# A two-layer conditioned FFN with routed experts: the front rebuilt with scaled columns, per-profile 136-column tables and routing sums kept in PSUM

### What is the reference?

```python
# layer 0, per batch: c = amp**dt * cos(freq*dt), s = amp**dt * sin(freq*dt)
out0 = c * x0 - s * x1
out1 = s * x0 + c * x1                       # x0, x1: even and odd features
x = x + tanh(rotated @ weight @ aux_weight1 @ aux_weight2 + bias)
# layer 1, per batch with p = profile_ids[b]
z = relu(x @ down_w[p] + down_b[p])
y = x + z @ up_w[p] + up_b[p]
n = (y - mean(y)) * rsqrt(var(y) + 1e-5) * ln_g[p] + ln_b[p]
e = argmax(n @ Wr.T + br)                    # per token
x = x + relu(n @ W1[e].T + b1[e]) @ W2[e].T + b2[e]
```

### What was edited?

Rotation: groups 0 and 1 keep the rotation matrices. Groups 2 to 7 multiply the columns of x by rows of cosines and sines (two VectorE operations of 128x512) and let TensorE add three products with the fused weight and its negative. The wave rows are made by a transpose, written to DRAM, and loaded back as broadcasts. x + tanh moves from GpSimd to VectorE.

Adapter, norm and router: centring and the router's weights are folded into tables of 136 columns per profile (128 features and 8 logits), made once at the start. One pair of matmuls per batch then gives the centred rows and the raw logits with tokens on the partitions. ScalarE takes the variance with Square and a sum; VectorE scales and shifts rows and logits in one piece. The transposes to and from the norm, bn_stats, and the separate router matmul are gone. The up bias is added on ScalarE, and only the down weights are loaded per batch.

Routing: counts stay in one PSUM bank and are never reset, areas included. The stages stand one after the other, two groups deep, where five groups were in flight. Tiles are all written out, with 12 buffers for rows and results; a tile's residual and result share a buffer, and the store reads its token numbers from the row itself.

```diff
-            def rotate(g):
-                pe.wait_ge(s_rot, GB * (g + 1))
-                for i in range(GB):
-                    op = nc.tensor.matmul(ps_h[:, i * P:(i + 1) * P], u[:, g % 2, i * P:(i + 1) * P],
-                                          rot[:, g % 2, i, :], start=True, stop=True)
+            def turned(g):
+                pe.wait_ge(s_m, 2 * (g - TURNED + 1))
+                pe.wait_ge(s_tanh, g)
+                nc.tensor.matmul(ps_h[:, :], wp[:, :], xc[:, g % 2, :], start=True, stop=False)
+                nc.tensor.matmul(into[:, :, 0], wp_neg[:, :], split[:, :, 1], start=False, stop=False)
+                nc.tensor.matmul(into[:, :, 1], wp[:, :], split[:, :, 0], start=False, stop=True).then_inc(s_h, 1)
...
+            def scaled(g, wave):
+                nc.vector.tensor_tensor((xc, xs)[wave][:, g % 2, :].rearrange("p (f two) -> p f two", two=2),
+                                        x1T[:, g, :].rearrange("p (f two) -> p f two", two=2),
+                                        tab[:, g - TURNED, wave, :].unsqueeze(2).broadcast_to((P, GB * PAIRS, 2)),
+                                        ALU.mult).then_inc(s_m, 1)
...
+            def centred(g, profiles):
+                for i in range(GB):
+                    nc.tensor.matmul(y_at(g, i, 0, YW), x1b[:, g % 2, i * P:(i + 1) * P], plane(xmap, profiles[i]),
+                                     start=(i % 2 == 0), stop=False, skip_group_check=True)
+            def up(g, profiles):
+                for i in range(GB):
+                    op = nc.tensor.matmul(y_at(g, i, 0, YW), zT[:, g % 2, i * P:(i + 1) * P],
+                                          plane(zmap, profiles[i]), start=False, stop=True, skip_group_check=True)
...
+            def variance(g):
+                for i in range(GB):
+                    op = nc.scalar.activation(square[:, i, :], y_at(g, i, 0, P), ACT.Square, scale=float(P) ** -0.5,
+                                              accum_out=var[:, g % 2, i:i + 1])
...
+            def normalise(g, i, p):
+                nc.vector.scalar_tensor_tensor(out=payload[:, b, XN:PW], in0=y_at(g, i, 0, YW),
+                                               scalar=rstd[:, g % 2, i:i + 1],
+                                               in1=plane(rowtab[:, :, 0, :], p),
+                                               op0=ALU.mult, op1=ALU.mult).then_inc(s_norm, 1)
+            def shift(g, i, p):
+                nc.vector.tensor_tensor(payload[:, b, XN:PW], payload[:, b, XN:PW],
+                                        plane(rowtab[:, :, 1, :], p), ALU.add).then_inc(s_xn, 1)
...
# TensorE, per turn of the front
+            for t in range(2, GROUPS):
+                down(t - 1)
+                rows_x1(t - 1)
+                turned(t)
+                profiles = loaded(PE, prof_s, (t - 1) * GB, PROFILES - 1, GB)
+                centred(t - 1, profiles)
+                up(t - 1, profiles)
+                prefix(t - 2)
...
# VectorE, per turn of the front
+                scaled(t + 1, 0)
+                scaled(t + 1, 1)
+                normalised(t - 2)
+                pick(t - 2, 0)
+                pick(t - 2, 1)
+                pick(t - 2, 2)
+                pick(t - 2, 3)
+                add_x(t)
+                pick(t - 2, 4)
+                find_slot(t - 2, 0)
+                find_slot(t - 2, 1)
...
# TensorE, the expert tiles
-            tiles_between(1, SOON // 3)
-            pe.wait_ge(s_experts, 1)
-            tiles_between(SOON // 3, TILES // 3 - 1)
+            for t in range(2, TILES):
+                if t == SOON:
+                    pe.wait_ge(s_experts, 1)
+                if t + 1 < TILES:
+                    hidden(t + 1)
+                if t + 2 < TILES:
+                    turn_tile(t + 2)
+                output(t)
```

More of the change, by code:

```diff
@@ L177, in adaln_moe @@
         d_small = sem("d_small")
+        d_pall = sem("d_pall")
+        d_waves = sem("d_waves")
         d_x = [sem(f"d_x{g}") for g in range(GROUPS)]
+        d_tab = [sem(f"d_tab{g}") for g in range(GROUPS)]
         d_cond = [sem(f"d_cond{g}") for g in range(GROUPS)]
@@ L184, in adaln_moe @@
         d_dummy = sem("d_dummy")
[L185 to L186 removed]
+        d_rows = [sem(f"d_rows{k}") for k in range(SLOTS)]
+        d_res = [sem(f"d_res{k}") for k in range(SLOTS)]
         s_const = sem("s_const")
+        s_areas = sem("s_areas")
         s_t1 = sem("s_t1")
@@ L261, in cols, with plane @@
             return slice(b % GB * P, b % GB * P + P)
[L263 to L268, removed]
+        def plane(table, e):
+            return table[:, bass.ds(e, 1), :].rearrange("p a c -> p (a c)")
         @block.sync
@@ new lines, in _ @@
+            load_x(0)
+            load_x(1)
+            sp.wait_ge(d_prof, 16)
+            load_cond(0)
+            load_x(2)
+            load_cond(1)
+            load_x(3)
+            sp.wait_ge(d_waves, 16)
+            load_tab(2)
+            load_cond(2)
+            load_tab(3)
+            load_x(4)
+            load_cond(3)
+            load_tab(4)
+            load_x(5)
+            load_tab(5)
+            load_x(6)
+            load_tab(6)
+            load_cond(4)
+            load_x(7)
@@ L294, in _ @@
             sp.wait_ge(s_tiles, 1)
-            starts = loaded(SP, tile_r, 0, DUMMY)
+            starts = loaded(SP, tile_r, 0, DUMMY, 3)
             sp.wait_ge(d_scatter, 16 * SOONER * GB)
[L297 to L326, removed]
+            for t in range(0, SOON, 3):
+                if t:
+                    starts = loaded(SP, tile_r, t, DUMMY, 3)
+                for k in range(3):
+                    load_rows(t + k, starts[k])
@@ L329, in _ @@
+            sp.wait_ge(s_padrow, 1)
+            ends = loaded(SP, pad_row, 0, DUMMY - P, EXPERTS)
+            for e in range(EXPERTS):
+                sp.dma_start(rows_d[bass.ds(ends[e], P), :], pad[:, :]).then_inc(d_pads, 16)
             sp.wait_ge(s_tiles, 2)
+            starts = loaded(SP, tile_r, SOON, DUMMY, 3)
             sp.wait_ge(d_late, 16 * (BATCHES - SOONER * GB))
@@ L332, in _ @@
             sp.wait_ge(d_dummy, 16)
-            load_more(SOON // 3 - 1, TILES // 3 - 1)
+            for t in range(SOON, TILES, 3):
+                if t > SOON:
+                    starts = loaded(SP, tile_r, t, DUMMY, 3)
+                for k in range(3):
+                    load_rows(t + k, starts[k])
         @block.gpsimd
@@ L471, in _, with store @@
-            for t in range(6 + (TILES - 6) // 6 * 6, TILES + 3):
-                result_ready(t - 3)
-                if t < TILES:
-                    take_ids(t % 3, t % 6, 16 * (t // 3 + 1))
-                store((t - 3) % 3, (t - 3) % 6)
-            for k in range(3):
-                pool.wait_ge(d_res[k], 16 * (TILES // 3))
+            def store(t):
+                pool.wait_ge(s_res, t + 1)
+                pool.indirect_dma_start(
+                    out=out_rows,
+                    out_offset=bass.IndirectOffsetOnAxis(ap=rows[:, t % SLOTS, ID:ID + 1].bitcast(I32), axis=0),
+                    in_=res[:, t % SLOTS, :], in_offset=None, bounds_check=last_token, oob_is_err=False)\
+                    .then_inc(d_res[t % SLOTS], 16)
@@ new lines, in _ @@
+            routing_constants()
+            for t in range(2, GROUPS + 2):
+                deviation(t - 2)
+                if t == 3:
+                    pool.wait_ge(s_const, N_ALL + 2)
+                if 3 <= t < GROUPS:
+                    scatter(t - 3)
+                if t == GROUPS:
+                    scatter(GROUPS - 3, (0, 1))
+            scatter(GROUPS - 3, (2, 3))
+            scatter(GROUPS - 2)
+            scatter(GROUPS - 1)
+            for t in range(TILES):
+                store(t)
@@ L480, in _ @@
+            for k in range(SLOTS):
+                pool.wait_ge(d_res[k], 16 * len(range(k, TILES, SLOTS)))
         @block.scalar
@@ new lines, in _ @@
+            for t in range(1, GROUPS):
+                relu_z(t - 1, profiles)
+                copy_x1(t - 1)
+                tanh(t)
+                if t == 1:
+                    copy_rows(1, 1)
+                    copy_rows(1, 0)
+                variance(t - 1)
+                profiles = loaded(ACTE, prof_s, t * GB, PROFILES - 1, GB)
+                add_up_bias(t, profiles)
+            relu_z(GROUPS - 1, profiles)
+            copy_x1(GROUPS - 1)
+            copy_tile(0)
+            variance(GROUPS - 1)
@@ L575, in _ @@
+            for t in range(TILES):
+                relu_lo(t)
+                if t + 1 < TILES:
+                    copy_tile(t + 1)
         @block.tensor
@@ L689, in prefix @@
-                if g >= 1:
-                    pe.wait_ge(s_slot, g)
-                oh = onehot[:, g % 2, :, :].rearrange("p b e -> p (b e)")
-                nc.tensor.matmul(ps_pre, before[:, :], oh, start=True, stop=False, skip_group_check=True)
-                for back in range(1, GB):
-                    n = (GB - back) * EXPERTS
```

(197 more changed lines are left out.)

833 lines of the change are left out of this document (336 added, 497 removed).

### What did one profiled run look like?

The page is one execution under the profiler, slowest core; times in us unless marked ns, Lnnn a source line. Parts: engine busy times, 40 slices in busy tenths (PEclk is TensorE's granted clock), DMA queues, the critical chain, the costliest instruction groups (busy, mean ns, idle before and its releaser), DMA issues. The chain is left out here.

```text
span 180.0 us, 4918 instructions
## 1 busy us (share of the span) xinstructions
PE 152.9 (85%) x1299; PEld 145.7 (81%) x1300; DVE 127.2 (71%) x506; ACT 75.6 (42%) x221; POOL 114.2 (63%) x161
## 2 busy tenths in 40 slices
PE   6659985979698949929997498999999999999992
PEld 6549985969597849819997396999999999999992
DVE  2757899999474847965456817777877787778761
ACT  3625663674639431432442214333443344434430
POOL 6668892647677868487257772557555755565564
PEclk9999999999969996995599759999999999999999
DMA  4766677699942113324222662334323433333300
GB/s 121 218 180 183 175 213 204 180 292 376 412 159 89 59 59 122 104 103 120 65 71 95 222 221 87 91 90 115 93 80 94 108 89 84 93 97 109 93 25 0
DMA packets 18321, 24.26 MB, mean 135 GB/s; under 512 B 3281, under 2 KB 14547, under 8 KB 18178
## 3 DMA queue, kind: packets, MB, share of 16 engines
q1 hardware_dynamic: 14898, 17.37, 33.0%
q0 software_dynamic: 2832, 6.50, 10.3%
q10 hardware_dynamic: 576, 0.21, 0.5%
HBM read 16.51 MB, written 8.01 MB: 136 GB/s over the span
## 5 line engine op out<-in xcount | busy, mean ns | idle before, releaser
L429 POOL DMA_INDIRECT out<-res,ids x39 | 38.6, 990 | 19.2 <-issue 14.8
L722 PE MATMUL bank<-tileT,stage 128*128 128x128 f32 x312 | 44.7, 288 | 5.1 <-ACT tileT L546 2.3
L733 PE MATMUL bank<-w_s,hT 128*128 x312 | 43.8, 285 | 2.3 <-issue 0.9
L551 ACT ACTIVATE hT<-bank,stage 128x128 f32<-128x128 f32 x78 | 24.3, 363 | 50.0 <-PE bank L722 48.6
L722 PEld LDWEIGHTS bank<-tileT,stage 128*128 128x128 f32 x312 | 40.6, 203 | 5.9 <-issue 4.6
L733 PEld LDWEIGHTS bank<-w_s,hT 128*128 128x128 f32 x312 | 39.3, 198 | 5.1 <-issue 5.0
L414 POOL DMA_INDIRECT expert_rows<-payload,slot x32 | 32.1, 1004 | 14.5 <-issue 8.0
L1064 DVE TENSOR_SCALAR hT<-bank,stage 128x128 f32<-128x128 f32 x78 | 23.7, 346 | 12.7 <-PE bank L722 6.9
L1049 DVE TENSOR_SCALAR stage<-w_s 128x644 f32 x39 | 21.6, 555 | 9.1 <-issue 4.8
L534 ACT ACTIVATE xnT<-bank,cond_s 128x128 f32<-128x128 f32 x32 | 12.0, 457 | 11.0 <-PE bank L662 7.2
L425 POOL TENSOR_TENSOR ids<-rows,zero_i 128x1 int32<-128x1 int32 x39 | 7.1, 184 | 14.5 <-DVE res L1115 13.3
(11 more groups left out here) (125 smaller groups left out, 240.0 us busy)
## 6 DMA issues: line engine op xcount, KB each, us to landing
rows<-expert_rows SPq DMA_DIRECT2D x39, 130.0 KB
cond_s<-in_cond SPq DMA_DIRECT2D x32, 130.0 KB, 2.2
w_s<-in_w SPq DMA_DIRECT2D x1, 2064.0 KB
x1T<-in_xT SPq DMA_DIRECT2D x8, 256.0 KB, 3.1
w_s<-in_w SPq DMA_DIRECT2D x1, 2048.0 KB
expert_rows<-pad SPq DMA_DIRECT2D x8, 130.0 KB
out<-res,ids POOLq DMA_INDIRECT x39
w_s<-in_b SPq DMA_DIRECT2D x1, 512.0 KB
```

The lines of the kernel that those rows point to most:

```text
L429: pool.indirect_dma_start(out=out_rows, out_offset=bass.IndirectOffsetOnAxis(ap=ids[:, i:i + 1], axis=0), in_=res[:, k, :], in_offset=None ...
L551: op = nc.scalar.activation(hT[:, k, c * P:(c + 1) * P], ps_lo[:, c * P:(c + 1) * P], ACT.Relu, bias=stage[:, k, FF + c:FF + c + 1])
L722: op = nc.tensor.matmul(half[:, c * P:(c + 1) * P], stage[:, k, c * P:(c + 1) * P], tileT[:, k, :], start=True, stop=True)
L733: op = nc.tensor.matmul(ps_out[k][:, 0:P], hT[:, k, c * P:(c + 1) * P], w2_e, start=(c == 0), stop=(c == CHUNKS - 1))
```

### How long did it take before?

| | value |
|---|---|
| time, median of 3 runs | 182.33 us (181.74 to 183.38) |
| the profiled execution's time | 181.74 us |
| its span | 180.0 us |
| busy TensorE (PE), VectorE (DVE), ScalarE (ACT), GpSimd (POOL) | 152.9, 127.2, 75.6, 114.2 us |
| mean granted TensorE clock | 0.932 of full speed |
| DMA | 24.26 MB, mean 135 GB/s |

### What was expected?

VectorE was taken to fill the front and TensorE to limit the tiles; first tile at 68 us, 74 us of tiles, 7 us routing and scatter wait, 5 us tail: span 154 us, time 156 us, range 147 to 168.

### Faster or slower?

The edit saved 9.5% of the run time.

The changed kernel takes 167.85 us (median, 163.75 to 170.37), the kernel before 181.96 us in the same comparison: ratio 0.905, 95% interval 0.899 to 0.911. The profiled execution took 165.07 us, with a span of 163.3 us. It was forecast at 156 us.

What follows compares the result with a forecast made beforehand.

Steps and rivals of the forecast that it cites:

- The first tile: Start of the first expert tile on TensorE: forecast at 68 us, 13 us sooner than the 81.4 us of before.
- the turn: One group's pass through the new front: about 7 us expected, six groups of 7.2 us ending at 66 us.
- group 2: First group rotated with wave rows: put at 23 us, as tables and wave rows through DRAM lengthen the start.
- the tile: Expert tiles, limited by TensorE: 1.89 us each, 39 tiles in 74 us, their matmuls left alone by the change.
- the tail: End of the kernel behind the tiles: forecast at 5 us.
- The sum: Whole span: first tile at 68 us, 74 us tiles, 7 us routing and scatter wait, 5 us tail: 154 us.
- the routing of the last two groups and the wait for the last scatters: Time added to the tiles after the first tile starts: 7 us.
- the pace hardly improves; the depth does: Front: about 7 us a group against 6.6 us between old rotations; gain from fewer turns, first tile 13 us sooner.
- the front's limit: VectorE in the front: full before (7.97 of 8.00 us, 28 to 36 us), some 6.5 us per group after.
- the chain from variance to prefix sums: New front: variance, 1.04 us power on GpSimd, normalise, pick, prefix; gives about 7 us a group.
- the slower side: Engines locked over 10 us a group, wave rows late, register loads raising tiles to 2.3 us: 190 us; slower 0.09.

### Why was the prediction right on the direction and 12 us too low?

**The main cause.** The kernel is faster (ratio 0.905; the profiled spans differ by 16.7 us, the medians by 14) because the new front has the last group's slots, the places in DRAM that its tokens are scattered to, 16.6 us sooner, at 81.7 us and not 98.3 us. Behind that point both kernels need the same time to the end, 81.6 and 81.7 us. About half of the 16.6 us, 8.4 us, is there when the first group is routed (31.8 and not 40.2 us). The other half, 8.2 us, comes from the pace of the next seven groups, 7.1 and not 8.3 us each. The new tile part gives nothing by itself: with the old front and the new tile part alone the kernel took 182.63 us against 181.65. The new front with the old tile part was not run.

Part of the better pace is matrix work taken out of the turn: with twelve transposes put back per group, 5.9 of the 8.2 us were lost again and the ratio rose to 0.935. Another part may be the clock, which no run separates. From the first slot to the last the granted clock was 0.85 of full speed before and 0.97 after. While the old kernel routed its last groups beside the first tiles, TensorE had next to no idle time and the clock was at 0.72 (us, busy, clock, DMA share, GB/s):

```profile
81.40:98.50 17.10, 16.26 (x129) 16.02 (x129) 8.86 (x39) 6.09 (x18) 9.39 (x12) 0.72 0.30 92
```

That a group passes through fewer stages now is the likely reason for the first 8.4 us, but how much each removed stage gives was not tried.

**What held.** The first tile was forecast at 68 us and started at 70.0; the turn at 7.2 us and was 7.1; group 2 at 23 us and came at 25.4, where VectorE had waited up to 5.7 us for wave rows from DRAM; the tile at 1.89 us and was 1.89; the tail at 5 us and was 3.4. The range of 147 to 168 us held the median of 167.85 us at its very edge, which is luck: the steps below were off by more than that margin.

**The step that failed.** The sum gave 7 us to the routing of the last two groups and the wait for the last scatters. From the first tile to the end there were 163.3 - 70.0 = 93.3 us; less 39 tiles of 1.89 us (73.7) and 3.4 us of tail, that leaves 16 us. These 9 us more, and the first tile 2 us late, less 2 us in tail and tiles, are the 9 us by which the span of 163.3 us passed the 154 us forecast; the median lies another 2.8 us above the profiled execution, which no run explains.

TensorE's idle gaps behind the first tile are 10.1 us. Of these, 3.73 us and 1.71 us wait for ScalarE's copy of a tile, and that copy for a signal of TensorE which came late: its updates are recorded 4.4 and 2.5 us behind the end of the transpose. 2.71 us more is VectorE doing norm and expert choice of group 7 ahead of a tile's ReLU. The clock was at half speed in two stretches of 3.4 us as well.

I had counted GpSimd's scatters as GpSimd's own time only. What that misses is shown by a kernel with two runs of six added indirect stores, back to back, that write nothing, in the steady tiles: they cost 16 us, and ScalarE and VectorE stood waiting for finished matmuls for 5.5 and 3.1 us in the first. The Trainium skill, "DMA: Bandwidth & Descriptors", section "SWDGE vs HWDGE vs iDMA", says that GpSimd makes the descriptors of its DMAs in software and puts them in rings in SBUF; whether that writing is what holds TensorE's signals, no run here shows. Nor do the runs show whether the matmuls end late or only their signals.

Spacing the last twelve scatters by a clear took away the late signals between 74 and 93 us, but the scatters ended 5.9 us later, signals came late behind them, the clock was at 0.74 and not 0.91 from 74 to 94 us, and the time stayed, at 168.05 us. So these delays are real, but that edit gained nothing.

**Three readings that were wrong though the sum used them.** First, "the pace hardly improves; the depth does" set the 6.6 us between rotations of the old front against the 7.2 us expected. The old front rotated its groups faster than it finished them; its slots came every 8.3 us. The pace of the last stage was the one to read, and it improved. Second, VectorE was taken as the front's limit, from a stretch of the old front in which it is full (28 to 36 us), and put at 6.5 us a group for the new one. Later in the old front, from 46 to 54 us, it was busy for 4.6 of 8.0 us, and in the new one for 4.7 of 7.0 us (44 to 51 us). That the turn came out at 7.1 us all the same fits the chain from variance to prefix sums, which the forecast also put at about 7 us, and not VectorE's load. Third, the sum ran on from the first tile as if its start set the end. With both last groups routed ahead of any tile, the first tile started 12.0 us later (82.0 us), and the time rose by some 2 us by the ratio (0.915, interval 0.905 to 0.926) and by 4.9 us between the profiled spans. The 11.4 us by which the first tile comes sooner go with the gain but aren't its cause.

**What sets the pace of the new front** doesn't look like one engine. VectorE stands idle for 2.11 us in a turn for the prefix signal; with the wide multiplies moved into that gap it waits 1.68 us for GpSimd's power instead, and seven groups still take 49.9 us (ratio 0.918). Twelve more transposes on TensorE lengthen seven groups to 55.8 us. So the loops through TensorE, VectorE and GpSimd seem near each other in length; relief of VectorE's wait alone showed nothing, and relief of the others was not tried.

Of the slower side (turns over 10 us, late wave rows, 2.3 us a tile) only the wave rows came: VectorE waited 5.7 and 2.0 us for them at groups 2 and 3. Register loads for each tile left it at 1.89 us.

### What carries over to other kernels?

In a pipeline with stages many turns apart, read the pace at the last stage and the time at which the last group leaves it, not at the first stage. Here the end stood 80 to 83 us behind that point in every kernel that had three or four tiles started by then, with quite different fronts (the one with the twelve added indirect stores aside); with no tile started by then it stood 86.7 us behind. So starting the next phase 12 us earlier beside it won 2 to 5 us. When GpSimd issues indirect DMAs in a row, charge the other engines too: with about as much time between them as each takes, no late signals were recorded, though here the time won by that was lost again. When a removed wait shows no gain, look at the next loop through the same engine before blaming the edit.

### What did the runs show of the hardware?

- Indirect DMAs on GpSimd 0.3 us apart (each takes 1.0 us) delay the signals of TensorE's matmuls by 1 to 5.7 us, even with no row written. At 0.9 us apart no signal over 0.4 us late is recorded in some 40 us of steady tiles. The delay often shows in the rows as idle time "remote", when no instruction's recorded end lies near the signal. No delay over 1 us is recorded for signals of VectorE and ScalarE there.
- SyncE is held up beside them too: eight plain DMA issues took it 8.0 us beside indirect DMAs 0.3 us apart, and 4.0 us with these spaced to 0.9 us.
- Around such a pause the granted clock of TensorE fell: it was at 1.00 from 120 to 137 us, at 0.79 of full speed on average from 137 to 150 us, which holds a pause of 5.2 us, and at 0.93 from 150 to 160 us.
- The same lateness is in the kernel before. Its VectorE waits the longer for a prefix sum that TensorE's timeline has at 55.0 to 55.3 us (2.54 us of idle time in front, the signal 1.8 us late):

```profile
57.12 0.19 DVE L927 TENSOR_TENSOR place<-bank,area 128x32 f32<-128x32 f32 x1 [2.54 <-remote]
```
